# First layer of a four-layer graph network: six elementwise operations of the node stage given from VectorE to GpSimd in six of seven batches

**Trace summary.** One profiled execution on the slowest core, in us unless ns is written; L12 is line 12 of the kernel. 1 busy time (PEld: TensorE's weight loads), 2 busy tenths in 40 slices (PEclk: granted clock), 3 DMA queues, 4 the chain that ended last, 5 costly groups with the idle time before them and its releaser, 6 DMA issues. The chain is left out here.

```text
span 5522.4 us, 121087 instructions
## 1 busy us (share of the span) xinstructions
PE 4842.4 (88%) x44054; PEld 4202.8 (76%) x44055; DVE 4455.9 (81%) x10502; ACT 2093.2 (38%) x3285; POOL 1781.6 (32%) x1792
## 2 busy tenths in 40 slices
PE   6788888888888887799996899999969999997998
PEld 5566666666666666566664899999969999986888
DVE  7777777777777777798996899999976666667998
ACT  2111111111111111355553233333328888874776
POOL 0677777777777776000000222122210000000000
PEclk9999999999999999899997999999979999997999
DMA  2100000000000000222221000000003333320000
GB/s 88 27 2 2 2 2 2 2 2 2 2 2 2 2 2 2 114 115 112 109 112 57 2 2 2 2 2 2 2 9 106 97 97 98 99 79 2 8 8 11
DMA packets 145181, 191.13 MB, mean 35 GB/s; under 512 B 61017, under 2 KB 113957, under 8 KB 144546
## 3 DMA queue, kind: packets, MB, share of 16 engines
q1 hardware_dynamic: 93570, 179.66, 10.1%
q0 software_dynamic: 50176, 3.31, 1.0%
q10 hardware_dynamic: 1056, 2.86, 0.2%
HBM read 92.47 MB, written 93.22 MB: 34 GB/s over the span
## 5 line engine op out<-in xcount | busy, mean ns | idle before, releaser
L622 POOL DMA_INDIRECT records<-terms,idx x1568 | 1528.5, 975 | 509.9 <-issue 491.6
L1615 ACT ACTIVATE gC<-qC 128x768 fp32r<-128x768 f32 (+3 forms) x1176 | 965.4, 821 | 797.6 <-PE qC L1656 633.2
L448 DVE SCALAR_TENSOR_TENSOR junk<-pK,key,earlier 128x128 f32<-128x128 f32 (+3 forms) x1568 | 768.8, 545 | 35.5 <-issue 33.7
L534 PE MATMUL pG<-run,hT 49*128 49x98 f32 x3136 | 793.4, 432 | 0.0
L584 ACT ACTIVATE run<-pR 49x49 f32<-49x49 f32 x392 | 80.9, 206 | 1809.5 <-PE pT L512 1809.5
L77 DVE TENSOR_TENSOR g<-iota_b,recs 128x768 bf16<-128x768 bf16 (+1 forms) x1176 | 624.7, 561 | 173.5 <-PE qC L1660 166.9
L534 PEld LDWEIGHTS pG<-run,hT 49*128 49x128 f32 x3136 | 697.1, 324 | 71.0 <-issue 71.0
L1762 PE MATMUL qO<-Xr,gC 128*128 128x258 f32 (+1 forms) x4802 | 740.8, 290 | 9.1 <-ACT gC L1615 9.0
L508 PE MATMUL pK<-ident_b,ts_b 128*128 128x128 bf16 x1572 | 379.6, 297 | 324.9 <-DVE junk L448 322.9
L1762 PEld LDWEIGHTS qO<-Xr,gC 128*128 128x128 f32 x4802 | 626.6, 190 | 14.4 <-ACT gC L1615 11.9
L1762 PE MATMUL qO<-A,gC 128*128 128x132 f32 x4802 | 627.0, 281 | 0.0
(11 more groups left out here) (317 smaller groups left out, 7663.6 us busy)
## 6 DMA issues: line engine op xcount, KB each, us to landing
sl_f<-tables SPq DMA_DIRECT2D x343, 192.0 KB, 2.4
tables<-ring SPq DMA_DIRECT2D x147, 384.0 KB, 2.3
records<-terms,idx POOLq DMA_INDIRECT x1568, 2.1
tables<-ring SPq DMA_DIRECT2D x49, 416.0 KB, 2.4
sl_f<-tables SPq DMA_DIRECT2D x49, 224.0 KB, 2.5
records<-null SPq DMA_DIRECT2D x31, 256.0 KB, 9.5
recs<-records SPq DMA_DIRECT2D x1, 4866.0 KB, 14.0
B<-in_x SPq DMA_DIRECT2D x1, 2744.0 KB
```

The lines of the kernel that those rows point to most:

```text
L448: ins = v.scalar_tensor_tensor(out=junk[:, w % 2, k, 0:(k + 1) * P], in0=pK[w % 2][:, 0:(k + 1) * P], scalar=key[:, bass.ds(g * GROUP + co ...
L534: mm = pe.matmul(pG[w % 2][:, k * 2 * NT:(k + 1) * 2 * NT], hT[:, w % 2, k, :], run[:, w % 2, :, :].rearrange("p a b -> p (a b)"), start=T ...
L622: gp.indirect_dma_start(rec_d, bass.IndirectOffsetOnAxis(ap=idx[:, k:k + 1], axis=0), rec[:, k, :], None).then_inc(s_sent[g % 2], 16)
L1615: act.activation(Cs[:, u % 2, 0:n, :], pC[u % 2][:, 0:n, :], ACT.Copy).then_inc(s_cs, 1)
```

**Starting point.**

- median of three runs: 5525.17 us (5522.56 to 5526.66)
- profiled execution, its own time: 5524.46 us
- its span in the trace: 5522.4 us
- busy, whole span: PE 88%, DVE 81%, ACT 38%, POOL 32%
- first layer's passes: about 2230 to 2960 us of the span
- there, PE's matmuls waited for DVE's one-hots: 30.4 us in 35 waits, the longest 7.7 us
- there, DVE waited for PE's matmuls: 64.2 us in 97 waits

**Reference program.**

```python
# first layer
msg = (node_states[src] + rel_vec) @ W_msg.T + b_msg
agg = jax.ops.segment_sum(msg, dst, num_segments=n_nodes)
agg = agg / jnp.maximum(deg, 1.0)[:, None]
return node_states @ W_self.T + b_self + agg
...
x = _layernorm(x + L0(x))
# second layer, what one node needs by itself
h_self  = jax.nn.relu(feat_in @ W0.T + b0).reshape(n, H, DS)
h_neigh = jax.nn.relu(feat_in @ W1.T + b1).reshape(n, H, DS)
att_neigh = _lrelu(jnp.einsum('nhd,hd->nh', h_neigh, attention[1]))
...
feat_self = (h_self - mean) * scale[1] * jax.lax.rsqrt(var) + offset[1]
```

**Change tried.** In the first layer's node stage, six operations on 128 x 896 f32 elements are issued by GpSimd and no longer by VectorE, in all batches but the last: the division of the sums by the degree, the residual, the product with the attention vector, and scale, offset and sum of the normalized own features. GpSimd waits on `s_step` for each and counts it up by one; VectorE skips the number (`by_pool`) and keeps its other steps, which wait as before. The first step of a batch on VectorE now also waits until all steps of the batch before are counted.

```diff
+                            if k == 1:
+                                for m in range(NB - 1):
+                                    T = slice(m * G7, (m + 1) * G7)
+                                    At, Bt = acc[:, T, 0:P], B[:, T, :]
...
+                                    steps(2)
+                                    gp.tensor_tensor(At, At, per_tile(sd[:, :]), ALU.mult).then_inc(s_step, 1)
+                                    steps(3)
+                                    gp.tensor_tensor(Bt, Bt, At, ALU.add).then_inc(s_step, 1)
+                                    steps(7)
+                                    gp.wait_ge(s_read, pn(m, 6))
+                                    gp.tensor_tensor(sqr[:, :, :], A[:, T, 0:P], vector(0), ALU.mult).then_inc(s_step, 1)
+                                    steps(15)
+                                    gp.tensor_tensor(Hn[:, :, :], Hn[:, :, :], vector(1), ALU.mult).then_inc(s_step, 1)
+                                    steps(16)
+                                    gp.tensor_tensor(Hn[:, :, :], Hn[:, :, :], vector(2), ALU.add).then_inc(s_step, 1)
+                                    steps(17)
+                                    gp.tensor_tensor(Bt, Hn[:, :, :], W1[:, :, :], ALU.add).then_inc(s_step, 1)
...
+                            def by_pool(ins=None):
+
+                                if m == NB - 1:
+                                    step(ins())
+                                else:
+                                    n[0] += 1
+
...
                                 if at == (1, 1):
+                                    after()
                                     final_rows()
...
                                 if at == (1, 2):
-                                    after()
-                                    step(v.tensor_tensor(At, At, per_tile(sd[:, :]), ALU.mult))
+                                    if m == NB - 1:
+                                        after()
+                                    by_pool(lambda: v.tensor_tensor(At, At, per_tile(sd[:, :]), ALU.mult))
...
```

More of the change, by code:

```diff
@@ L1098, in _, with vector, steps @@
                                     gp.tensor_tensor(wt[:, i % 2, :, 2, :], twice(wrest, NT), wt[:, i % 2, :, 1, :], ALU.subtract).then_inc(s_wt, 1)
+                            if k == 1:
+                                for m in range(NB - 1):
+                                    T = slice(m * G7, (m + 1) * G7)
+                                    At, Bt = acc[:, T, 0:P], B[:, T, :]
+                                    def vector(j):
+                                        return vec[:, j, :].unsqueeze(1).broadcast_to([P, G7, P])
+                                    def steps(n):
+                                        gp.wait_ge(s_step, m * STEPS[k] + n)
+                                    steps(2)
[11 more added lines that the diff above has]
+                                    gp.tensor_tensor(Bt, Hn[:, :, :], W1[:, :, :], ALU.add).then_inc(s_step, 1)
                             gp.wait_ge(s_o, NT * U + PRE)
@@ L1315, in node @@
                                 if at == (1, 2):
-                                    after()
-                                    step(v.tensor_tensor(At, At, per_tile(sd[:, :]), ALU.mult))
+                                    if m == NB - 1:
+                                        after()
+                                    by_pool(lambda: v.tensor_tensor(At, At, per_tile(sd[:, :]), ALU.mult))
                                 if at == (1, 4):
-                                    after()
-                                    step(v.tensor_tensor(Bt, Bt, At, ALU.add))
+                                    if m == NB - 1:
+                                        after()
+                                    by_pool(lambda: v.tensor_tensor(Bt, Bt, At, ALU.add))
                                 if at == (1, 5):
@@ L1330, in node @@
                                 if at == (5, 2):
-                                    v.wait_ge(s_read, pn(m, 6))
-                                    step(v.tensor_tensor(sqr[:, :, :], A[:, T, 0:P], vector(0), ALU.mult))
+                                    if m == NB - 1:
+                                        v.wait_ge(s_read, pn(m, 6))
+                                    by_pool(lambda: v.tensor_tensor(sqr[:, :, :], A[:, T, 0:P], vector(0), ALU.mult))
                                 if at == (5, 3):
@@ L1348, in node @@
                                 if at == (6, 5):
-                                    after()
-                                    step(v.tensor_tensor(Hn[:, :, :], Hn[:, :, :], vector(1), ALU.mult))
+                                    if m == NB - 1:
+                                        after()
+                                    by_pool(lambda: v.tensor_tensor(Hn[:, :, :], Hn[:, :, :], vector(1), ALU.mult))
                                 if at == (6, 6):
-                                    after()
-                                    step(v.tensor_tensor(Hn[:, :, :], Hn[:, :, :], vector(2), ALU.add))
+                                    if m == NB - 1:
+                                        after()
+                                    by_pool(lambda: v.tensor_tensor(Hn[:, :, :], Hn[:, :, :], vector(2), ALU.add))
                                 if at == (6, 7):
-                                    after()
-                                    step(v.tensor_tensor(Bt, Hn[:, :, :], W1[:, :, :], ALU.add))
+                                    if m == NB - 1:
+                                        after()
+                                    by_pool(lambda: v.tensor_tensor(Bt, Hn[:, :, :], W1[:, :, :], ALU.add))
                             if k == 2:
```

**Predicted.** PE was taken to set the pace of the first layer's long pass, with DVE close behind. PE idle won back less DVE slowing, 6 x (4.1 - 0.8) = 20 us saved, gave 5505 us, range 5497 to 5524.

**Outcome.** The kernel now needs 0.72% more time.

The changed kernel takes 5565.22 us (5561.29 to 5569.07) against 5525.4 us for the kernel before beside it: 39.8 us slower, ratio 1.0072 (1.0061 to 1.0083; the figures in brackets behind a ratio are its 95% interval). The profiled execution has a span of 5564.8 us. The forecast was 20 us faster.

What follows compares the result with a forecast made beforehand.

Steps and rivals of the forecast that it cites:

- What bounds the stage: First layer's long pass: PE sets the pace, DVE falls behind in tiles 5 and 6, PE idles about 4.1 us a node stage.
- The limit it drew from this: Six node stages: only PE's idle time can come back, at most 6 x 4.1 = 24.6 us.
- What an operation costs on POOL: Moved operations of 896 elements with two inputs: 2 to 3 us each, about 15 us of POOL a batch.
- The hand-overs: DVE's next dependent step comes three units (5 us) after the residual pair, others have more room: no lasting stall.
- the way to a slower kernel: POOL needs 5 us or more an operation, DVE waits for the residual pair, PE loses 3 to 5 us a batch.
- what POOL does to DVE beside it: POOL slows DVE by a tenth, 1.35 to 1.50 us; about 8 us in tiles 5 and 6 give 0.8 us back.
- The prediction's own sum: Over six batches, PE idle won back less DVE slowing: 6 x (4.1 - 0.8) = 20 us saved.
- the 15 us on POOL: POOL time of the moved operations a batch, of which about 8 us were said to fall in tiles 5 and 6.
- 3 to 5 us lost a batch: PE's loss if DVE waits 5 us or more for the residual pair, given as about 5540 us in all.
- the four operations of the dense part: Tiles 5 and 6: 4 x 1.09 = 4.3 us taken from DVE, as much as PE loses; tile 1's two give little.

**Why the prediction was wrong.**

**What bounds the stage.** The prediction said that PE sets the pace of the first layer's long pass, that DVE falls behind where the node stage is dense, and that PE then loses 4.1 us a batch waiting for one-hots. That held: the six waits of a node stage add up to 4.1 us before. The limit it drew from this, 24.6 us to gain at most, was not put to the test, as no run gained anything.

**What an operation costs on POOL.** Estimated 2 to 3 us, measured 1.9 to 2.3 us. The Trainium skill, GPSIMD Engine Reference, section 3.1, puts a two-input f32 operation at about twice VectorE's time; 2.07 us against 1.09 us here agrees.

**The hand-overs.** The prediction held that DVE would not wait for POOL's results for long, and named such waits, with an operation of 5 us or more, as the way to a slower kernel. Neither came: with only scale, offset and sum moved, whose result is not needed for some 15 us, the kernel still took 17.6 us more. The kernel did become slower, but by another cause.

**The step that failed: what POOL does to DVE beside it.** The prediction read a product of 1.35 us that took 1.50 us beside POOL as a slowing by a tenth, and took 0.8 us a batch for it. It is an exclusion and not a slowing. While POOL runs an operation that reads SBUF, a one-hot of DVE, which has two inputs in SBUF, stands until POOL's instruction ends: up to 2.43 us instead of 0.55, six times a batch. That takes 10.1 us a batch from DVE, where the change gave it 6.5. In the second layer it looked small because the DVE product started only 0.29 us before the end of POOL's operation (3288.88 against 3288.22 + 0.95), and so it lost 0.15 us. Beside the changed kernel's operation of 2.32 us (2561.62 to 2563.94) the one-hot started 2.01 us before the end and lost 1.88 us. In both the loss is what was left of POOL's operation, less 0.13 or 0.14 us, so one rule fits both. The old kernel kept whole, with 36 such POOL products added that nobody waits for, took 5590.9 us against 5526.4; with memsets in their place, which read nothing, 5526.6 us. This is the main cause of the slower kernel. The rule stands in the Trainium skill, SBUF — State Buffer, section "Who interferes with whom"; both runs agree with it.

With 10.1 us where 0.8 stood, DVE has 10.1 - 6.5 = 3.6 us more to do a batch, and in a whole period PE's idle time grew by 3.7 us, where the prediction had it fall by 3.3. The prediction's own sum would then give 6 x (4.1 - 10.1), 36 us slower; that this lies near 39.8 is luck, as it still has PE win back 4.1 us a batch and leaves out the clock. Two figures of the working were loose as well, without weight for the outcome: four of six operations are 10 of the 15 us on POOL and not 8, and 3 to 5 us lost a batch make 5543 to 5555 us and not 5540.

**A term that was missing: the clock.** The other 3.2 us of such a period are matmuls at the lower clock: the mean granted clock fell from 1.00 to 0.95. Before, the longest of the regular pauses was 1.12 us, and the granted clock stayed at 1.00. The exclusion packs the loss into two pauses, 2.29 and 3.64 us, and after them the matmuls take 0.51 instead of 0.33 us for 3 to 5 us. Together: 3.7 + 3.2 = 6.9 us. Three of the five whole periods grew by 6.8 to 6.9 us, the first two by 5.7 and 5.4 us, 31.65 us in all.

**A second missing term: the end of the pass.** A node stage opens on VectorE with the reciprocal of the degree. From the sixth such reciprocal to the seventh, which opens the last batch's stage, the time grew from 88.65 to 95.22 us, by 6.57 us. Of these, 3.0 us are the division and the residual once more. The other 3.6 us are not the hold on the one-hots: POOL still has scale, offset and sum of the sixth batch to do there. A memset of 5.49 us stands behind them in its order and so comes 3.6 us later, and VectorE's copy and tensor_scalar before the seventh reciprocal end only with it. Together 31.65 + 6.57 = 38.2 us arise in the first layer's pass. The medians differ by 39.8 us, the two profiled executions by 42.4 us in their spans; where the rest of these arises was not located.

**Where the parts stand.** The prediction gave the gain to the four operations of the dense part (attention product, scale, offset, sum) and little to the two before it (division, residual). Division and residual alone on POOL cost 10.3 us. Scale, offset and sum alone cost 17.6 us, 3.6 of them at the end of the pass. The attention product alone cost 1.6 us, with an interval that includes zero: its one-hot lost 1.09 us for 1.09 us removed. All but the attention product together cost 38.4 us, 10.5 more than 10.3 + 17.6; in the traces of the first layer's pass the surplus is 5.8 us, with the same pauses and longer or more frequent stretches of slow clock. Why the clock stays low for longer there is open, and the rest of the 10.5 us was not located.

**What to carry to other kernels.**

Before work is moved from VectorE to GpSimd, look at the VectorE instruction that it will meet: if that one has two SBUF inputs and GpSimd's reads SBUF, VectorE can lose nearly GpSimd's whole duration, here 10.1 us for 6.5 us saved. A mean over a group (551 to 611 ns) hides such holds; look at single instructions beside the other engine. What stands behind the moved work in GpSimd's order comes later too, here for 3.6 us once. And a lead of three units covers short delays but not a block of 5.6 us, which TensorE then pays for a second time in clock.

**What the runs showed that was not expected.**

A memset, which left the one-hots alone, does hold other DVE instructions. Timeline of the kernel after, at the end of the stage:

```profile
2998.46 0.57 PE L1699 MATMUL qC<-terms,g 128*128 128x128 bf16 x7
...
2999.11 2.01 DVE L1220 TENSOR_TENSOR A<-A,total 128x128 f32<-128x128 f32 x1
...
3001.05 2.07 POOL L1121 TENSOR_TENSOR terms<-terms,vec 128x896 f32<-128x896 f32 x1
3001.59 0.56 DVE L1192 TENSOR_REDUCE total<-qO 128x128 f32<-128x384 f32 x1 [0.48 <-PE qO L1799]
...
3005.21 5.49 POOL L1125 MEMSET terms<- 128x6468 f32 x1
3005.52 5.20 DVE L1344 COPY deg_in<-A 128x7 f32<-128x7 f32 x1
3005.60 5.13 DVE L1345 TENSOR_SCALAR sd<-A 128x7 f32<-128x7 f32 x1
3010.76 0.20 DVE L1347 RECIPROCAL sd<-sd 128x7 f32<-128x7 f32 x1
```

The same place in the kernel before:

```profile
2964.23 0.57 PE L1660 MATMUL qC<-terms,g 128*128 128x128 bf16 x7
...
2967.39 5.49 POOL L1100 MEMSET terms<- 128x6468 f32 x1 [736.98 <-PE qO L1760]
...
2971.19 1.72 DVE L1311 COPY deg_in<-A 128x7 f32<-128x7 f32 x1
...
2972.95 0.20 DVE L1314 RECIPROCAL sd<-sd 128x7 f32<-128x7 f32 x1
```

A reduction with its only input in PSUM runs in its usual 0.56 us in the middle of a POOL product, while an addition of two SBUF tiles takes 2.01 us instead of 0.29. And a copy and a tensor_scalar of seven elements, 0.16 us each elsewhere, end with the memset 5.2 us later. The Trainium skill, SBUF — State Buffer, section "Who interferes with whom", names copies and tensor_scalar as operations that can take both port pairs; these two rows agree.

The reciprocal behind them follows the end of the memset in both kernels. It starts 8.72 us after the count matmuls of the last unit in the kernel before (2964.23 to 2972.95) and 12.30 us after them in the kernel after (2998.46 to 3010.76). These 3.6 us are the later start of the memset, 6.75 us instead of 3.16 us after the same matmuls, since POOL's last product must end first; in the kernel with only scale, offset and sum on POOL they are 3.6 us as well.

The pause of 2.29 us was followed by the lower clock in four of six batches when only the division and the residual were on POOL, and in five of six when the last three operations were there too: equal pauses, unequal price, 1.5 us apart.
